# Flips of the adjacency in two parts: right halves ahead of the first layer, left halves inside its first seven tiles

## What was changed

Each row tile is now loaded and flipped by halves. The right half (columns 1024 to 2047, which fill `adjT` tiles 8 to 15) is flipped ahead of the first layer, where whole rows were; two PSUM buffers take turns. The first layer works its tiles from 15 down, so only its second eight need the left halves: these are flipped inside tiles 0 to 6 (`LEFT_OF_TILE` gives the number after each half of a tile's logits), through one PSUM buffer. Twelve right halves and eight left halves are loaded as half rows of 0.5 MB into homes of their own, and all 16 whole rows are loaded once for the sum. The stores of a batch are spread between loads of the next. In the norm behind the first layer `xo` of all groups goes ahead of the copies into `xa`, the next group's sum and statistics stand between a group's statistics and its norm, and TensorE works on three output groups per quarter (`first_three`) in place of two. The post products of the first layer move to other PSUM banks, and ScalarE takes 10 column sums in place of 9.

```diff
-    T_LOADS = T // SLOTS
-    K_LOADS = (T - SLOTS) // SLOTS
-    LOADS = T_LOADS + K_LOADS
+    HALF_ROWS = T - SLOTS
+    LEFT = [15, 14, 13, 12, 0, 1, 2, 11, 3, 10, 4, 9, 5, 6, 7, 8]
+    LEFT_OF_TILE = [(0, 3), (1, 2)] + [(1, 1)] * 5 + [(0, 0)] * (T - 7)
...
-    ACT_COLS = 9
+    ACT_COLS = 10
...
-    FLIP_AFTER = [(2, 0), (2, 2), (2, 4), (2, 6), (2, 10), (2, 14), (3, 0), (3, 2), (3, 6), (3, 8), (3, 10), (3, 14)]
+    FLIP_AFTER = [(2, k) for k in range(0, T, 2)] + [(3, k) for k in range(0, T, 4)]
...
+        yv_L0 = work[:, 2, 0:T * C].rearrange("p (t c) -> p t c", c=C)
...
+        right_home = [rows[:, I // 2, I % 2 * HALF:(I % 2 + 1) * HALF] for I in range(8)] + \
+            [work[:, 3, 0:HALF], work[:, 3, HALF:N], xo[:, :, :].rearrange("p t c -> p (t c)"), work[:, 1, HALF:N]]
+        left_home = [xo[:, :, :].rearrange("p t c -> p (t c)"), xb[:, :, :].rearrange("p t c -> p (t c)")]
+        left_loads = [I for I in LEFT if I < 8]
...
+            def load_right(b, I):
+                sp.dma_start(right_home[I], rows_of(b, I)[:, HALF:N]).then_inc(right_loaded[I], DMA)
+
+            def load_left(b, n):
+
+                if n == 0:
+                    sp.wait_ge(right_flipped, b * T + 11)
+                elif n == 1:
+                    if b:
+                        sp.wait_ge(stored, b * NG * DMA)
+                else:
+                    sp.wait_ge(left_flipped, b * T + LEFT.index(left_loads[n - 2]) + 1)
+                sp.dma_start(left_home[n % 2], rows_of(b, left_loads[n])[:, 0:HALF]).then_inc(left_loaded[n % 2], DMA)
+
+            def load_K(b, J):
+
+                if J >= T - SLOTS:
+                    sp.wait_ge(right_flipped, b * T + 2 * (J % SLOTS) + 2)
+                else:
+                    sp.wait_ge(pool_added, b * T + (T - SLOTS - J))
+                    sp.wait_ge(dve_added, b * T + (T - SLOTS - J))
+                    if J + SLOTS >= T // 2:
+                        sp.wait_ge(left_flipped, b * T + LEFT.index(J + SLOTS) + 1)
+                sp.dma_start(rows[:, J % SLOTS, :], rows_of(b, J)).then_inc(k_loaded[J % SLOTS], DMA)
...
             def batch(b, last):
+
+                load_left(b, 0)
+                if b:
+                    store(b - 1, NG - 1)
                 for J in range(T - SLOTS - 1, -1, -1):
...
+                    load_K(b, J)
+                    for n in {11: (1,), 10: (2,), 9: (3,), 8: (4,), 7: (5, 6), 6: (7,)}.get(J, ()):
+                        load_left(b, n)
+                if last:
+                    for g in range(NG):
+                        store(b, g)
+                    sp.wait_ge(stored, (b + 1) * NG * DMA)
+                    return
+
+                sp.wait_ge(k_used, (b + 1) * T)
+                for I in (8, 9):
+                    load_right(b + 1, I)
+                sp.wait_ge(acc_done, b * ACC_ALL + (ACC_L1 + NG))
+                load_right(b + 1, 10)
+                sp.wait_ge(tile_used, b * 2 * TILES + 2 * TILES)
+                for I in (0, 1, 2, 3, 4, 5, 6, 11):
+                    load_right(b + 1, I)
+                sp.wait_ge(x_ready, b * X_ALL + X_L2)
+                load_right(b + 1, 7)
+
+                sp.wait_ge(x_ready, b * X_ALL + X_L3)
+                for g in (1, 2, 3, 0):
+                    sp.dma_start(xa[:, g * G:(g + 1) * G, :],
+                                 nodes_of(x, b + 1)[:, g * G:(g + 1) * G, :]).then_inc(x_loaded, DMA)
+                load_K(b + 1, 12)
+                load_K(b + 1, 13)
+                store(b, 0)
+                load_K(b + 1, 14)
+                store(b, 1)
+                load_K(b + 1, 15)
+                store(b, 2)
...
+            def flip_right(b, I):
+
+                if I < HALF_ROWS:
+                    pe.wait_ge(right_loaded[I], DMA * (b + 1))
+                    half_row = right_home[I]
+                else:
+                    pe.wait_ge(k_loaded[I % SLOTS], K_loaded(b, I))
+                    half_row = rows[:, I % SLOTS, HALF:N]
+                if I >= 2:
+                    pe.wait_ge(right_ready, b * T + I - 1)
+                for j in range(T // 2):
+                    last = pe.transpose(ps[:, 4 + 2 * (I % 2) + j // G, (j % G) * P:(j % G + 1) * P],
+                                        half_row[:, j * P:(j + 1) * P], ident[:, :])
+                last.then_inc(right_flipped, 1)
+
+            def flip_left(b, u):
+
+                I = LEFT[u]
+                if I < 8:
+                    n = left_loads.index(I)
+                    pe.wait_ge(left_loaded[n % 2], left_value(b, n))
+                    half_row = left_home[n % 2]
+                else:
+                    pe.wait_ge(k_loaded[I % SLOTS], K_loaded(b, I))
+                    half_row = rows[:, I % SLOTS, 0:HALF]
+                if u:
+                    pe.wait_ge(left_ready, b * T + u)
+                elif b:
+                    pe.wait_ge(post_read, b * X_ALL)
+                for j in range(T // 2):
+                    last = pe.transpose(ps[:, 2 + j // G, (j % G) * P:(j % G + 1) * P],
+                                        half_row[:, j * P:(j + 1) * P], ident[:, :])
+                last.then_inc(left_flipped, 1)
...
                             if i >= 2:
                                 product(i - 2, q // 2)
+                            for _ in range(LEFT_OF_TILE[i][q // 2]):
+                                flip_left(b, unit)
+                                unit += 1
...
+                def first_three():
+
+                    pe.wait_ge(pair_ready, b + 1)
+                    for g in range(3):
+                        narrow(g, g, xo, 0)
+                    for q in range(NG):
+                        pe.wait_ge(x_ready, b * X_ALL + X_L0 + (q + 1))
+                        for g in range(3):
+                            for k in range(q * G if q else 2, (q + 1) * G, 2):
+                                last = narrow(g, g, xo, k)
+                            if q == NG - 1:
+                                last.then_inc(acc_done, 1)
...
+                first_three()
                 for k in range(0, T, 2):
                     last = narrow(3, 3, xo, k)
-                    if k + 2 == T // 2:
+                    if k + 2 == G:
+                        hidden(0)
+                        hidden(1)
+                    if k + 2 == T // 2 + 2:
                         hidden(2)
                         message(0, 0, w1)
                         message(0, 1, w1)
...
+            def keep_right(b, I):
+
+                act.wait_ge(right_flipped, b * T + I + 1)
+                act.activation(adjT[:, T // 2:T, I * P:(I + 1) * P],
+                               ps[:, 4 + 2 * (I % 2):6 + 2 * (I % 2), :].rearrange("p a (j n) -> p (a j) n", n=P),
+                               ACT.Copy).then_inc(right_ready, 1)
+
+            def keep_left(b, u):
+
+                I = LEFT[u]
+                act.wait_ge(left_flipped, b * T + u + 1)
+                act.activation(adjT[:, 0:T // 2, I * P:(I + 1) * P],
+                               ps[:, 2:4, :].rearrange("p a (j n) -> p (a j) n", n=P),
+                               ACT.Copy).then_inc(left_ready, 1)
...
-                    if i >= 1:
-                        scale_features(i - 1)
+                        if h == 1 and i >= 1:
+                            scale_features(i - 1)
+                        for _ in range(LEFT_OF_TILE[i][h]):
+                            keep_left(b, unit)
+                            unit += 1
...
-                sum_columns(0, 6)
+                sum_columns(0, ACT_COLS)
                 keep_agg(ACC_L1, 0, 0)
                 keep_agg(ACC_L1, 1, 1)
-                sum_columns(6, ACT_COLS)
...
+                        for I in ((), range(0, 7), range(7, 12), range(12, T))[g]:
+                            keep_right(b + 1, I)
...
+                    if i == T // 2:
+                        dve.wait_ge(left_ready, (b + 1) * T)
...
+                units = [(0, 2), (2, 4)] + [(g * G, (g + 1) * G) for g in range(1, NG)]
+
+                def spread_L0(u):
+                    lo, hi = units[u]
+                    g = lo // G
+                    dve.wait_ge(post_done, b * X_ALL + (X_L0 + g + 1))
+                    for t in range(lo, hi):
                         at = (t % G * 2 + g % 2) * C
-                        last = dve.scalar_tensor_tensor(y[:, c, :], ps[:, 2 + g // 2, at:at + C], dw[:, t:t + 1],
+                        last = dve.scalar_tensor_tensor(yv_L0[:, t, :], ps[:, 4 + g // 2, at:at + C], dw[:, t:t + 1],
                                                         xa[:, t, :], ALU.mult, ALU.add)
...
+                    if u == 0:
+                        link(last)
                     else:
...
+                        last.then_inc(post_read, 1)
+                        seen(X_L0, g)
+                    for t in range(lo, hi):
+                        last = dve.bn_stats(stats[:, t, :], yv_L0[:, t, :])
                     link(last)
```

(137 more changed lines are left out.)

46 lines of the change are left out of this document (12 added, 34 removed).

## The program it belongs to

```python
# first layer (L0), per batch; W = adj
Ws = 0.5 * (W + swapaxes(W, -1, -2))
K  = Ws * sigmoid(U @ U.T)
d  = rsqrt(maximum(K.sum(-1), 1e-12))
L0 = w_scale * einsum('bnm,bmc->bnc', K * d[:, :, None] * d[:, None, :], x)
x = layernorm(x + L0)
# three layers with h = relu(adj @ (h @ W + b)), then an output layer
x = layernorm(x + L1(x, adj, nodemask))
# (adj @ x) / column sums, two weights and a bias
x = layernorm(x + L2(x, adj))
# relu(D^-1/2 (adj + I) D^-1/2 (x @ kernel))
x = layernorm(x + L3(x, adj))
```

## Baseline

| | before |
|---|---|
| time, median of 3 | 2541.26 us |
| profiled execution: time, span | 2542.01 us, 2540.2 us |
| TensorE busy | 2325.1 us (92%) |
| VectorE busy | 1784.5 us (70%) |
| ScalarE busy | 1381.6 us (54%) |
| GpSimd busy | 846.3 us (33%) |
| chain that ended last | TensorE 70%, VectorE 22%, ScalarE 3% |
| moved by DMA | 246.09 MB |

### Its profile

One profiled execution on the slowest core, in us unless ns is written; L12 is line 12 of the kernel. 1 busy time (PEld: TensorE's weight loads), 2 busy tenths in 40 slices (PEclk: granted clock), 3 DMA queues, 4 the chain that ended last, 5 costly groups with the idle time before them and its releaser, 6 DMA issues.

```text
span 2540.2 us, 31718 instructions
## 1 busy us (share of the span) xinstructions
PE 2325.1 (92%) x11584; PEld 1302.0 (51%) x11616; DVE 1784.5 (70%) x3734; ACT 1381.6 (54%) x1594; POOL 846.3 (33%) x665
## 2 busy tenths in 40 slices
PE   6899997999979998799987999879998799988998
PEld 5158451584515745167441674417744277442763
DVE  2889538894488934889358893588836888368884
ACT  6567166571665716667165661657626565265750
POOL 1802327023270233702346023460235503354032
PEclk9999999999999999999999999999999999999999
DMA  8500274002740027300373003730037201371000
GB/s 304 180 1 1 75 242 164 1 1 75 257 149 1 1 88 260 133 1 1 111 254 116 1 3 126 254 100 1 26 120 253 83 1 50 110 255 67 1 1 9
DMA packets 70333, 246.09 MB, mean 97 GB/s; under 512 B 40614, under 2 KB 41508, under 8 KB 41508
## 3 DMA queue, kind: packets, MB, share of 16 engines
q1 hardware_dynamic: 70180, 244.08, 28.0%
HBM read 239.86 MB, written 4.19 MB: 96 GB/s over the span
## 4 chain that ended last, share of the span: by engine, by line
PE 70%; DVE 22%; ACT 3%; issue 2%; POOL 1%; DMA 1%; DVEq 0%; POOLq 0%
PE ps L388 24%; DVE work L837 11%; PE ps L400 9%; PE ps L402 9%; PE ps L401 9%; PE ps L380 8%; DVE work L825 5%; PE ps L414 3%; PE ps L495 2%; ACT adjT L609 2%; PE ps L424 2%; PE ps L478 1%; POOL rstd L1044 1%; DVE work L864 1%; PE ps L482 1%
## 5 line engine op out<-in xcount | busy, mean ns | idle before, releaser
L930 DVE TENSOR_TENSOR adj_lo<-adjT,adj_hi 128x1024 fp32r<-128x1024 f32 x512 | 638.6, 1281 | 60.0 <-PE ps L402 43.2
L668 ACT ACTIVATE adj_hi<-adjT 128x1024 fp32r<-128x1024 f32 x512 | 541.0, 1060 | 203.0 <-PE ps L402 200.9
L400 PE MATMUL ps<-adj_hi,msg_hi 128*128 128x512 f32 x1024 | 412.5, 403 | 11.7 <-DVE adj_lo L930 9.5
L1044 POOL TENSOR_TENSOR rstd<-var,neghalf 128x4 f32<-128x4 f32 (+1 forms) x136 | 147.2, 1082 | 822.2 <-DVE var L786 781.8
L402 PE MATMUL ps<-adj_hi,msg_lo 128*128 128x512 f32 x1024 | 400.2, 391 | 0.0
L401 PE MATMUL ps<-adj_lo,msg_hi 128*128 128x512 f32 x1024 | 399.4, 390 | 0.0
L628 ACT ACTIVATE ps<-ps 128x1024 f32<-128x1024 f32 x256 | 257.4, 1008 | 200.3 <-PE ps L440 199.4
L641 ACT ACTIVATE work<-ps 128x512 f32<-128x512 f32 x96 | 57.4, 598 | 493.5 <-PE ps L388 430.7
L1057 POOL TENSOR_TENSOR work<-rows,adjT 128x1024 f32<-128x1024 f32 x128 | 302.3, 2361 | 67.9 <-DMA rows<-in_adj 50.9
L837 DVE SCALAR_TENSOR_TENSOR work<-ps,work 128x1024 f32<-128x1024 f32 x256 | 304.2, 1223 | 26.4 <-ACT ps L628 15.6
L609 ACT ACTIVATE adjT<-ps 128x1024 f32<-128x1024 f32 x256 | 248.8, 1022 | 119.7 <-PE ps L380 119.2
(11 more groups left out here) (98 smaller groups left out, 2367.9 us busy)
## 6 DMA issues: line engine op xcount, KB each, us to landing
rows<-in_adj SPq DMA_DIRECT2D x224, 1024.0 KB, 4.9
xa<-in_x SPq DMA_DIRECT2D x32, 128.0 KB, 2.5
out_x<-xb SPq DMA_DIRECT2D x32, 128.0 KB, 5.4
adjT<-in_L_gnn_U SPq DMA_DIRECT2D x1, 128.0 KB, 3.0
w<-in_L_gnn_W SPq DMA_DIRECT2D x2, 64.0 KB
b1b<-in_L_gnn_b SPq DMA_DIRECT2D x1, 64.0 KB
b2b<-in_L_gnn_b SPq DMA_DIRECT2D x1, 64.0 KB
mask<-in_nodemask SPq DMA_DIRECT2D x1, 64.0 KB
```

Of the source, the lines that this page charges most:

```text
L400: pe.matmul(ps[:, g, :], msg_hi[:, k, :], adj_hi[:, h, o, :], start=(k == 0), stop=False)
L668: act.activation(adj_hi[:, n % HI_SLOTS, :, :], piece(n), ACT.Copy).then_inc(hi_ready, 1)
L930: dve.tensor_sub(adj_lo[:, n % LO_SLOTS, :, :], piece(n), adj_hi[:, n % HI_SLOTS, :, :].bitcast(fp32)).then_inc(lo_ready, 1)
```

## Timing with the edit

New time over old: 0.9933, so faster.

The kernel with the change takes 2524.99 us (median of 4 runs, 2521.86 to 2526.64) against 2541.74 us: a ratio of 0.9933, 95% interval 0.9916 to 0.9951. It is faster by 17 us, where 60 were forecast.

A forecast was written before the change was run, and what follows sets the result against it. It took TensorE's flips, paced by ScalarE's copies, to bound the kernel ahead of a batch, and VectorE in the first layer. Savings of 17 + 3 + 40 = 60 us gave 2481 us, 2450 to 2515 in 8 of 10.

The forecast's parts named there:

- The norm step: Norm behind the first layer: with three groups per quarter and the second copy last, TensorE stays fed, saving 5 us per batch, 40 in eight.
- The flips in two parts: Half of each flip moves into the first layer's tiles: 17 us saved in seven transitions, 3 at the launch's start.
- the price of the seven tiles: First layer's first seven tiles: taking in the left half flips costs them 10 us per transition.
- The half flips that went from ahead of the first layer: Ahead of the fourth layer's last product some 13 half flips disappear, saving about 12.5 us per transition.
- the first two: First layer's first two tiles: three left flips each, 14 us in all, partly hidden behind VectorE's norm, priced at 3.5.
- the next five: Five later tiles, two left flips each: TensorE's work rises from 3.16 to about 5.1 us, costing 1.3 each, together 6.5.
- its way to the other side: Left flips queue behind sigmoids, half rows behind whole rows; seven tiles cost 18 us more, about 2545 us; slower: 0.08.
- The single PSUM buffer: First two tiles: left flips go one after another through one PSUM buffer, flip, copy and waits 2.3 us apiece.
- The start: Ahead of the launch's first layer: 10 MB loaded in place of 16 saves about 15 us, the tiles take 12 back.

## Review

### Why the prediction was wrong

**The norm step was right.** It forecast about 5 us per batch, 40 in all, from TensorE's gaps of 2.40 and 1.49 us between the first narrow products and from a slow stretch between them. The kernel before with the norm step alone took 2502.9 us against 2541.4: 38.5 us. In the trace 104 records run in 24.23 us without a gap, where 96 took 26.9 with the gaps.

**The flips in two parts were wrong, in the price of the seven tiles.** The forecast had them save 17 us in seven transitions and 3 at the start; they cost 22 us, the full change at 2525.0 less the norm step alone at 2502.9. The half flips that went from ahead of the first layer did save their time, 15.4 us a transition where 12.5 were forecast: all sixteen went, not some thirteen. The step that failed is the claim that the first seven tiles take only 10 us more, 3.5 in the first two, which get three left flips each, and 6.5 in the next five. In the mean of the seven later batches they took 18.6 us more: 7.7 in the first two (6.8 to 14.5) and 10.9 in the next five (20.5 to 31.4). The sum for the five counted TensorE's work (3.16 to 5.1 us a tile) and took it that every half row is there when its flip comes.

**The main cause is that it wasn't there.** TensorE's left flips waited 43.9 us for half rows from DMA. With six of the eight left half rows not loaded and all else kept, the kernel took 2475.1 us, 50 less, and the five tiles 24.4 us in every batch: 3.9 more than before, less than the 6.5 forecast. So the work of these five was no dearer than priced, and the half rows' lateness cost 7.0 us a batch there (31.4 against 24.4). Over five profiled executions with one handover per flip the span falls with this wait, one for one in the first four and by 5 us more in the last:

| left half rows | waits for them, us | span, us | span less waits |
|---|---|---|---|
| as in the change | 43.9 | 2524.8 | 2480.9 |
| three issued one place earlier | 26.8 | 2508.1 | 2481.3 |
| six cut to a quarter of their bytes | 18.9 | 2498.8 | 2479.9 |
| a quarter, and the three one place earlier | 10.0 | 2490.4 | 2480.4 |
| six not loaded | 0 | 2475.2 | 2475.2 |

That the forecast was missed by 44 us as well (2481 against 2525.0) is chance: the tiles cost some 65 us more than priced in eight batches, and the flips ahead of them gave 20 back. Where each flip was handed over in two pieces, the span fell faster than the wait: from 59.4 us of waits to 9.1 it went down by 75 us (2520.7 to 2445.5).

**Why they come late.** A half row is loaded into one of two homes (buffers), so it can be issued only when the flip two loads back has freed its home, and it stands in SyncE's order behind a whole row that waits for VectorE's sum. Counted from 1, the fourth, fifth and sixth half rows account for 31.9 of the 43.9 us. The fifth and sixth were issued 5.1 us after their home had come free, because SyncE stood at the whole row's wait; the fourth went out 0.4 us behind a whole row and took a median of 8.0 us to land. With these three issued ahead of the whole row they were not waited for in any batch, so their place in the order was the cause. The whole kernel gained little by that (2517.6 us, within the noise): the next late one, the eighth, was waited for 17.4 us in place of 6.5. The third and the eighth are issued within 0.2 us of their home coming free, and there the round trip is too long: in that run they took a median of 4.7 and 5.9 us to land, while a half tile takes TensorE 2.5 us (978.56 to 981.03 between two left flips that wait for nothing, in the kernel without the loads). A part of it is the whole row ahead: cut to a quarter of its bytes the eighth still landed 0.3 us after the whole row issued just before it. How much a third home or another order would take off the rest stays open.

The prediction did name late half rows, queued behind whole rows, as its way to the other side, and priced it: 18 us for the seven tiles, 2545 us. The size of the tiles was right for that case, 18.6 us. The time it gave was too high by 20 us, which is what the flips ahead of the tiles saved beyond their price (2.9 us in each of seven transitions). The case was held far too unlikely.

**The single PSUM buffer is the second cause: its round was priced rightly, how much of it hides was not.** The forecast had 2.3 us for a flip with its copy, 14 us for the six in the first two tiles, and let all but 3.5 hide behind VectorE, which was still finishing the norm. In the trace left flips follow each other there by 2.27 us (981.14 to 983.41), and wait for ScalarE's copies and no half row; but VectorE was done with the norm 3.2 us after the first logits (980.40 against 977.23), and the two tiles took 7.7 us more. Handed over by banks, so that ScalarE copies one half while TensorE fills the other, the change took 2520.6 us, no clear gain: waits for half rows rose to 59.4 us. Without the six loads the same handover was worth 22 us (2475.1 to 2452.8), all in the first two tiles.

So it is partly luck that the kernel without the six loads came near the forecast (2475.1 against 2481): its first two tiles cost 8.0 us where 3.5 were priced, and the flips ahead and the five tiles made up for it, with 2.9 and 2.6 us a batch better than priced.

**The start saved less.** The first logits were to come 15 us earlier, since 10 MB in place of 16 stand ahead of them; they came 11.1 us earlier, 44.28 in place of 55.40. The forecast rested on DMA at one row of 1 MB per 2.49 us. The last row's flip after the change still waits 0.52 us for DMA, the one before it 2.44; what took the other 4 us isn't shown. The first batch's seven tiles then took 16.6 us more where 12 were forecast, so the start lost 5 us where it was to save 3.

### What to carry to other kernels

Work moved into a stage with a free engine brings its loads along: check for each load when its buffer comes free, what stands ahead of it in the issuing engine's order, and whether its time to landing fits before its use. The average DMA share didn't show it here: 0.69 over the stage after the change, 0.71 before. Add up the waits load by load: a cure for three of them looked like a small gain because the wait moved on to a fourth. And where two parts of a change act in different stages, price and run them apart: here the norm step alone was better by 22 us than both.

### What the runs showed of the hardware that was not expected

What stood ahead of a load in the queue mattered more than its size. Half rows cut to 128 KB took a median of 4.0 to 4.8 us to land, hardly less than whole half rows of 512 KB (4.6 and 6.0) and whole rows of 1 MB (4.9). But one issued 0.4 us behind a whole row landed 0.3 us after that row, 4.7 to 4.9 us after its issue, while one with no whole row issued in the 5.6 us ahead of it took 2.3 to 2.6. The 128 KB loads of the features, ahead of which nothing of `adj` was issued for 33 us in the batch looked at, take a median of 2.6 us over the launch.

The Trainium skill, "DMA: Bandwidth & Descriptors", section "Anatomy of one DMA", gives for loads issued by GpSimd a fixed 2.0 us and bytes at 436 GB/s beside it; by that page 128 KB would take an estimated 2.3 us and 1 MB 4.4. These loads are issued by SyncE; the rows for 1 MB come near it, and so do those for 128 KB with no fresh whole row ahead. At the start, where DMA paced the flips of the kernel before, 1 MB per 2.49 us is 421 GB/s, which agrees with the page's rate.
